# Seven quarter products of h @ W2: where the norm sums, the W2 row pairs and the order of the products are placed

## The edit

Four things are moved. The squares of W2 are spread over four places, the norm of T1 is read ahead of the first two, and the sums over the partitions for W2 and for h are placed behind h tile 4 (was 2) and behind the fifth tile of the first product (was the first). The six pairs are mixed over h tiles 4 to 9 (were 2, 3, 4, 6, 7, 8), each in two parts: the last two of five pieces are split behind the next h tile. Pairs 1, 3 and 5 are loaded into W1 slots that h tiles have used up, the last pair has its own place for the store (`t_late`), and ScalarE's wait for that last store moves to `s_hi`. The product of T4, which needs no sum, is third (was fifth); its result is read by ScalarE, and the sums of h quarters are placed later.

```diff
@@ -156,20 +156,23 @@
 
 SQ1_AT = {0: range(SQ_A, SQ_A + 4), 1: range(SQ_A + 4, SQ_A + 8), 2: range(SQ_A + 8, 2 * FT)}
 W1_AT = {f: range(*v) for f, v in {3: (0, 3), 4: (3, 8), 5: (8, 12), 6: (12, 16)}.items()}
-SQ2_AT = {-1: range(0, 5), 0: range(5, 9), 1: range(9, 12)}
+SQ2_AT = {-1: range(0, 2), 0: range(2, 6), 1: range(6, 9), 2: range(9, 12)}
 SQZ_AT = {6: range(0, 3), 7: range(3, 6), 8: range(6, 8), 9: range(8, 10), 10: range(10, 12), 11: range(12, 14),
           12: range(14, 16)}
-MIX_AT = {2: 0, 3: 1, 4: 2, 6: 3, 7: 4, 8: 5}
-S_AT = {9: 0, 10: 1, 11: 2}
-SZ_AT = {0: 3, 2: 4, 4: 5}
+MIX_0 = 4
+MIX_BUFFERS = {1: (5, 6), 3: (6, 7), 5: (8, 9)}
+BUFFER_SLOTS = (1, 2, 5, 9, 10)
+S_AT = {10: 0, 11: 1}
+SZ_AT = {0: 2, 2: 3, 5: 4, 8: 5}
 
 NZ = 7 * RT
 BANKS = ((0, 1, 2, 3, 4), (0, 1, 2, 3, 4), (5, 6, 0, 1, 2), (3, 4, 5, 6, 0), (1, 4, 5, 6, 4), (2, 3, 0, 1, 6),
          (2, 3, 0, 1, 6))
-SECOND = ("B11", "B21", "T2", "T3", "T4", "T1", "B22")
+SECOND = ("B11", "B21", "T4", "T2", "T3", "T1", "B22")
 STAGED = ("T1", "T3", "T4", "T2", "B22")
 S_ORDER = [(s, i) for i in range(KT) for s in (1, 3, 2)] + [(4, i) for i in range(KT)]
-S4_AT = {10 + 2 * i: i for i in range(KT)}
+Z_SUMS_AT = {5: 4, 7: 5}
+S4_AT = {15 + 2 * i: i for i in range(KT)}
 
 
 def s_at(s, i):
...
@@ -237,7 +240,7 @@
         c = Carve(arena2, A2)
         hT = [c.take(MT * NT * P).rearrange("p (m d) -> p m d", m=MT) for _ in range(2)]
         s23_spare = c.take(4 * RH)
-        t_out = [hT[h][:, MT - 2:MT, :].rearrange("p m d -> p (m d)") for h in range(2)]
+        t_early = [hT[h][:, MT - 2:MT, :].rearrange("p m d -> p (m d)") for h in range(2)]
         c = Carve(arena2, A2)
         x2 = c.take(NT * D, F32).rearrange("p (t f) -> p t f", t=NT)
         yT_hi = c.take(FT * NT * P).rearrange("p (k d) -> p k d", k=FT)
...
@@ -250,8 +253,9 @@
         t_buf = [arena3[:, b * 2 * KT * NH:(b + 1) * 2 * KT * NH].rearrange("p (k h n) -> p k h n", k=KT, h=2)
                  for b in range(2)]
         at = 4 * KT * NH
-        s23 = [arena3[:, at + 4 * RH * k:at + 4 * RH * (k + 1)] for k in range(KT - 2)]
-        s23 += [s23_spare, arena3[:, (SLOTS - 2) * 2048:(SLOTS - 2) * 2048 + 4 * RH]]
+        t_late = [arena3[:, at + 5 * NH * h:at + 5 * NH * (h + 1)] for h in range(2)]
+        s23 = [s23_spare] + [arena3[:, at + 4 * RH * k:at + 4 * RH * (k + 1)] for k in range(KT - 2)]
+        s23 += [arena3[:, (SLOTS - 2) * 2048:(SLOTS - 2) * 2048 + 4 * RH]]
         s23 = [v.rearrange("p (s h d) -> p s h d", s=2, h=2) for v in s23]
         c = Carve(arena3, A3)
         yT_lo = c.take(FT * NT * P).rearrange("p (k d) -> p k d", k=FT)
...
@@ -416,14 +420,17 @@
 
 
         last_w = next(i for i, l in enumerate(loads) if l[:2] == ("split", "W"))
-        buffers = [stage[:, 0, :], stage[:, 1, :]] + extra
+        buffers = [stage[:, 0, :], stage[:, 1, :]] + extra + [slots[:, s, :].bitcast(F32) for s in BUFFER_SLOTS]
         at_buffer, before = [], []
         for i in range(len(loads)):
             b = i % 2
+            if loads[i][0] == "mix" and loads[i][2] // 2 in MIX_BUFFERS:
+                b = MIX_BUFFERS[loads[i][2] // 2][loads[i][2] % 2]
             if i >= last_w:
                 b = (last_w % 2, 1 - last_w % 2, 2, 3, 4, last_w % 2, 1 - last_w % 2, 2)[i - last_w]
             same = [k for k, (b2, _) in enumerate(at_buffer) if b2 == b]
-            at_buffer.append((b, len(same) + 1))
+            pairs = 2 * sorted(MIX_BUFFERS).index(loads[i][2] // 2) + 2 if b >= 5 else 0
+            at_buffer.append((b, pairs or len(same) + 1))
             before.append(same[-1] if same else None)
 
         def loaded(eng, i):
...
@@ -449,13 +456,17 @@
                 return wpd_hi[:, k, :], wpd_lo[:, k, :], PD_
             return w_hi[:, k, :], w_lo[:, k, :], WW_
 
+        def t_out(k):
+            return t_late if k == KT - 1 else t_early
+
         def mix_places(k, i):
 
             even, odd = (buffers[at_buffer[first_mix + 2 * k + j][0]] for j in range(2))
             if i < 2:
                 return (even, odd)[i][:, 0:NH], t_buf[i][:, k, 0, :], t_buf[i][:, k, 1, :]
             n0, n1 = ((4 * NH, 5 * NH), (0, D), (D, 2 * D))[i - 2]
-            return (odd[:, NH:D], even, odd)[i - 2], t_out[0][:, n0:n1], t_out[1][:, n0:n1]
+            o = t_out(k)
+            return (odd[:, NH:D], even, odd)[i - 2], o[0][:, n0:n1], o[1][:, n0:n1]
 
         def s_places(s, k):
 
...
@@ -525,6 +536,10 @@
                 b = at_buffer[i][0]
                 if before[i] is not None:
                     stage_freed(sp, before[i])
+                elif b >= 5:
+                    sp.wait_ge(S_["h_mm"], BUFFER_SLOTS[b - 5])
+                    if k >= 4:
+                        sp.wait_ge(S_["stage_lo"], mixed(k // 2 - 2, 4))
                 elif b >= 2:
                     sp.wait_ge(S_["o_mm"], NT)
                 m = rows(k, nrows[a])
...
@@ -648,10 +663,12 @@
             for k in range(KT):
                 gp.wait_ge(S_["stage_lo"], mixed(k, 4))
                 for h in range(2):
-                    gp.dma_start(t_dram[k, h], t_out[h]).then_inc(S_["t_stored"], 16)
+                    gp.dma_start(t_dram[k, h], t_out(k)[h]).then_inc(S_["t_stored"], 16)
+                if k == KT - 2:
+                    gp.wait_ge(S_["t_stored"], 32 * (KT - 1))
+                    for h in range(2):
+                        gp.memset(hT[h][:, MT - 2:MT, N:NT * P], 0.0).then_inc(S_["h_edge"], 1)
             gp.wait_ge(S_["t_stored"], 32 * KT)
-            for h in range(2):
-                gp.memset(hT[h][:, MT - 2:MT, N:NT * P], 0.0).then_inc(S_["h_edge"], 1)
             for g in range(2, 7):
                 q = STAGED.index(SECOND[g]) * NH
                 gp.wait_ge(S_["z_mm"], RT * (g - 1))
...
@@ -944,8 +962,6 @@
                 link(V.tensor_tensor(even[:, right], odd[:, right], even[:, right], ALU.subtract))
                 link(V.tensor_tensor(odd[:, right], odd[:, right], even[:, left], ALU.subtract))
                 V.tensor_tensor(odd[:, left], odd[:, right], odd[:, left], ALU.subtract).then_inc(S_["w2_mixed"], 1)
-                for i in range(3, 5):
-                    mix_lo(k, i)
 
             def mix_lo(k, i):
 
...
@@ -1042,21 +1058,24 @@
                     dve.wait_ge(S_["h_hi"], i + 1)
                     V.tensor_tensor(hT[1][:, mt, n0:n0 + n], val[:, i % 2, 0:n], hT[0][:, mt, n0:n0 + n],
                                     ALU.subtract).then_inc(S_["h_lo"], 1)
-                if mt == 2:
+                if mt == MIX_0:
                     norms_ready(3)
                     link(V.tensor_scalar(bound[:, W2_:W2_ + 1], norms[:, W2_:W2_ + 1], 2.0, None, ALU.mult))
                     pow2(slice(W2_, W2_ + 1), link, "w2_scaled")
-                if mt in MIX_AT:
-                    mix(MIX_AT[mt])
-                    if MIX_AT[mt] == KT - 2:
-                        b = buffers[at_buffer[first_mix + MT - 1][0]]
-                        dve.wait_ge(S_["stage_lo"], mixed(KT - 2, 4))
-                        V.memset(b[P // 2:P, :], 0.0).then_inc(S_["w2_edge"], 1)
+                if mt == BUFFER_SLOTS[-1] - 1:
+                    dve.wait_ge(S_["h_mm"], BUFFER_SLOTS[-1])
+                    V.memset(buffers[-1][P // 2:P, :], 0.0).then_inc(S_["w2_edge"], 1)
+                if mt - MIX_0 - 1 in range(KT):
+                    for i in range(3, 5):
+                        mix_lo(mt - MIX_0 - 1, i)
+                if mt - MIX_0 in range(KT):
+                    mix(mt - MIX_0)
                 if mt in S_AT:
                     sums_of(S_AT[mt])
 
 
             sums_of(SZ_AT[0])
+            sums_of(SZ_AT[2])
             norms_ready(4)
             zc = slice(Z_, Z_ + 1)
             link(V.scalar_tensor_tensor(bound[:, zc], norms[:, H_:H_ + 1], ipw[:, H_:H_ + 1], norms[:, W2_:W2_ + 1],
...
@@ -1085,23 +1104,21 @@
                                                  ALU.subtract)
                 ins.then_inc(S_["z_lo"], 1)
 
-            sums_of(SZ_AT[2])
-            sums_of(SZ_AT[4])
             for n in range(RT, NZ):
                 g, r = divmod(n, RT)
                 b = bank[BANKS[g][r]]
                 u2, u3 = z_acc[:, 1, r, :], z_acc[:, 1, RT + r, :]
-                if g > 1:
+                if g > 2:
                     dve.wait_ge(S_["z_mm"], n + 1)
-                if g == 2:
+                if g == 3:
                     dve.wait_ge(S_["z_kept"], r + 1)
                     V.tensor_tensor(u2, b, u2, ALU.add).then_inc(S_["z_part"], 1)
-                elif g == 3:
+                elif g == 4:
                     dve.wait_ge(S_["z_part"], r + 1)
                     V.tensor_tensor(u3, b, u2, ALU.add).then_inc(S_["z_part"], 1)
-                elif g == 4:
                     dve.wait_ge(S_["z_part"], RT + r + 1)
-                    z_sum(g, r, u3, b, ALU.subtract)
+                    dve.wait_ge(S_["z_kept"], RT + r + 1)
+                    z_sum(g, r, u3, z_acc[:, 0, RT + r, :], ALU.subtract)
```

(68 more changed lines are left out.)

## The program it belongs to

```python
def _gcn_conv(x, W, b, src, dst, inv_sqrt_deg, n_nodes):
    h = x @ W
    norm = inv_sqrt_deg[src] * inv_sqrt_deg[dst]
    msg = h[src] * norm[:, None]
    out = jax.ops.segment_sum(msg, dst, num_segments=n_nodes)
    return out + b
...
h = _gcn_conv(x, W1, b1, src, dst, inv_sqrt_deg, n)
h = jax.nn.relu(h)
out = _gcn_conv(h, W2, b2, src, dst, inv_sqrt_deg, n)
```

## Baseline

| what | before |
|---|---|
| median of 3 runs | 798.46 us |
| the profiled execution | 796.44 us, its span 794.5 us |
| TensorE busy | 702.3 us (88%) |
| VectorE busy | 435.7 us (55%) |
| ScalarE busy | 329.0 us (41%) |
| h tiles, line 1882 | 864 matmuls, 159.2 us busy |
| quarter products, line 1919 | 630 matmuls, 138.0 us busy |
| granted TensorE clock at 270 to 285 us, 405 to 415 us, 438 to 460 us | 0.71, 0.50, 1.00 |

### Profiler output for the unedited kernel

One profiled execution on the slowest core, in us unless ns is written; L12 is line 12 of the kernel. 1 busy time (PEld: TensorE's weight loads), 2 busy tenths in 40 slices (PEclk: granted clock), 3 DMA queues, 4 the chain that ended last, 5 costly groups with the idle time before them and its releaser, 6 DMA issues.

```text
span 794.5 us, 11108 instructions
## 1 busy us (share of the span) xinstructions
PE 702.3 (88%) x4092; PEld 385.4 (49%) x4092; DVE 435.7 (55%) x873; ACT 329.0 (41%) x638; POOL 123.9 (16%) x162
## 2 busy tenths in 40 slices
PE   4477779999798499999829999999999999989996
PEld 3366555555354255555404444444445578434443
DVE  7488552335531156465789456435876767953122
ACT  5366562664556755764653642211135245200000
POOL 1259950000000000000000000001910010300000
PEclk9797798999899699999969999999999999999999
DMA  4400002253444333333201473212421022011111
GB/s 143 182 5 4 4 3 84 81 160 101 138 146 150 108 120 119 120 120 112 81 0 36 140 266 120 86 45 105 170 62 55 1 89 81 0 54 54 54 53 48
DMA packets 24079, 69.50 MB, mean 87 GB/s; under 512 B 4503, under 2 KB 7319, under 8 KB 24016
## 3 DMA queue, kind: packets, MB, share of 16 engines
q1 hardware_dynamic: 18256, 46.40, 18.1%
q0 software_dynamic: 5760, 22.22, 7.6%
HBM read 55.38 MB, written 12.98 MB: 86 GB/s over the span
## 4 chain that ended last, share of the span: by engine, by line
PE 53%; DVE 16%; ACT 12%; DMA 10%; issue 5%; POOL 2%; SPq 1%; ACTq 0%; DVEq 0%; POOLq 0%
PE psum L1919 17%; PE psum L2009 10%; PE psum L1947 8%; DMA stage<-in_W 7%; PE psum L1882 7%; PE psum L1758 4%; DVE arena L933 3%; PE psum L1679 2%; PE psum L1718 2%; ACT junk L1311 2%; ACT junk L1473 2%; ACT arena L1333 2%; DMA arena<-arena 2%; DVE arena L1187 1%; ACT val L1509 1%
## 5 line engine op out<-in xcount | busy, mean ns | idle before, releaser
L1882 PE MATMUL psum<-arena 128*128 128x417 f16 (+1 forms) x864 | 159.2, 346 | 6.4 <-ACT val L1509 5.1
L1919 PE MATMUL psum<-arena 128*128 128x512 f16 x630 | 138.0, 382 | 0.0
L1882 PEld LDWEIGHTS psum<-arena 128*128 128x128 f16 x864 | 85.5, 99 | 79.4 <-ACT val L1509 5.9
L2009 PE MATMUL psum<-arena 128*128 128x512 f16 (+1 forms) x480 | 105.2, 379 | 0.6 <-DVE arena L1204 0.6
L1919 PEld LDWEIGHTS psum<-arena 128*128 128x128 f16 x630 | 62.1, 99 | 75.0 <-issue 2.1
L1679 PE MATMUL psum<-adj,arena 128*128 128x417 f16 (+3 forms) x480 | 91.0, 350 | 4.6 <-DVE val L1005 4.4
L1947 PE MATMUL psum<-arena,adj 128*128 128x512 f16 (+3 forms) x400 | 87.8, 379 | 0.0
L2009 PEld LDWEIGHTS psum<-arena 128*128 128x128 f16 (+1 forms) x480 | 48.1, 100 | 55.9 <-DVE arena L1204 0.9
L1679 PEld LDWEIGHTS psum<-adj,arena 128*128 128x128 f16 (+1 forms) x480 | 47.5, 100 | 45.4 <-issue 5.0
L1947 PEld LDWEIGHTS psum<-arena,adj 128*128 128x128 f16 (+3 forms) x400 | 40.1, 100 | 44.5
L1267 DVE SCALAR_TENSOR_TENSOR arena<-psum,small,arena 128x512 f32<-128x512 f32 (+1 forms) x40 | 27.6, 746 | 62.0 <-PE psum L2009 46.1
(11 more groups left out here) (278 smaller groups left out, 826.2 us busy)
## 6 DMA issues: line engine op xcount, KB each, us to landing
stage<-in_W SPq DMA_DIRECT2D x32, 384.0 KB, 3.1
stage<-in_W SPq DMA_DIRECT2D x22, 512.0 KB, 3.4
arena<-in_x SPq DMA_DIRECT2D x18, 512.0 KB, 7.7
w_sums_dram<-arena POOLq DMA_DIRECT2D x12, 640.0 KB, 5.9
arena<-w_sums_dram POOLq DMA_DIRECT2D x10, 768.0 KB, 6.5
stage<-in_WT SPq DMA_DIRECT2D x12, 512.0 KB, 3.6
out<-arena POOLq DMA_DIRECT2D x9, 512.0 KB, 2.9
stage<-in_WpdT SPq DMA_DIRECT2D x16, 135.5 KB, 2.1
```

The lines of the kernel that those rows point to most:

```text
L1882: ins = T.matmul(bank[3 * (mt % 2) + j][0:m, 0:n], w1_slot[mt][:, wp, k, 0:m], t1T[tp][:, k, n0:n0 + n], start=(k == 0 and q == 0), stop=( ...
L1919: ins = T.matmul(bank[BANKS[g][r]], first_factor(g, hp, k, r), t_buf[g % 2][:, k, wp, :], start=(k == 0 and q == 0 and not onto), stop=(k ...
L2009: ins = T.matmul(bank[q0 + j][0:m, :], yp[:, k, t * P:t * P + m], wp[:, k, j * 512:(j + 1) * 512], start=(k == 0 and q == 0), stop=(k == F ...
```

## A guess before measuring

TensorE was taken as the limit, but for holes of 28.6 us that ScalarE leaves; less 15 us of waits given back or left, a gain of about 14 us: 784 us, between 772 and 794 us 8 times in 10.

## Timing with the edit

New time over old: 0.9943, so faster.

| | median | runs | ratio to before (95% interval) |
|---|---|---|---|
| before | 798.46 us | 20 | |
| changed | 793.17 us | 20 | 0.9943 (0.9926 to 0.9959) |

A forecast was written before the change was run, and what follows sets the result against it.

The forecast's parts named there:

- holes of 28.6 us: TensorE's idle time ahead of the W2 norm sum (10.91 us), last h tile (2.02) and h norm sum (15.69).
- 8 us of new waits at the last h tiles: TensorE waits again at the last h tiles by about 8 us, the part of ScalarE's lag not absorbed.
- 7 us among the first two products: Waits of about 7 us that stay on TensorE among the first two products.
- both holes: TensorE's holes ahead of the norm sums: W2's 10.91 us should go, h's 15.69 us can be filled.
- ScalarE's turn: Tile, pair's second half, store wait, next pair's third piece: 17 us for pairs 1 to 4, against TensorE's 13.
- 7 us of slack: At the h tiles, about 7 us of slack absorbs part of ScalarE's 16 us lag behind TensorE.
- hardly sooner than before the change: Sums of h quarters start hardly sooner, but the T4 product, 20 us, stands ahead of tiles that need them.

## Looking back

### Why the direction was right and the size wrong

The change made the kernel faster by 0.57%, about 5 us (798.46 to 793.17 us); 14 us were forecast, as holes of 28.6 us in TensorE's time that go, less 8 us of new waits at the last h tiles and 7 us among the first two products.

**The main cause.** The change wins on TensorE and loses most of it on ScalarE. It wins because TensorE no longer stands behind two norm sums: with the sum for W2 put back behind h tile 2 alone the kernel took 812.61 us (20 us more than the changed one, by the ratios), and with the sum for h put back behind the first product tile alone 800.56 us (7 us more). It loses because ScalarE, which reads every h tile, now waits between two tiles until the stored part of a W2 pair has left its place: four waits of 5.7 to 8.4 us, 28.9 us together, where the longest before the change was 0.51 us. With other places for these parts, so that only those four waits are gone, the kernel took 771.62 us: 22 us less than the changed one. That is where the gain went.

**Right: both holes go.** The forecast said that holes of 10.91 and 15.69 us ahead of the norm sums would be removed or filled. In the trace after the change no idle time stands before either sum, and TensorE is 17.6 us ahead at the end of h tile 8. A wait of 3.06 us ahead of h tile 2 went too, which was not forecast.

**Right in kind, wrong in size: ScalarE's turn.** The forecast priced ScalarE's turn (read a tile, finish a pair, wait for its store, third piece of the next pair) at 17 us for each of four pairs, against 13 us of TensorE, a lag of 16 us. Measured, the relus of tiles 6 and 9 start at 314.41 and 368.95 us, 18.2 us apart for each tile, and a tile takes TensorE 12.86 us. Over the four turns from 296.42 us, when tile 5's relu starts, that is 72.5 us against 51.4, a lag of 21.1 us. A fifth turn was overlooked: ScalarE waits 5.47 us for the last pair's load, and h tile 10 lies in the very place that the fifth store empties, so that its relu starts at 386.58 us, 17.6 us after the one before. With it the lag is 25.9 us.

**The step that failed: slack.** The forecast let 7 us of slack, time by which ScalarE can be late while nobody waits, absorb part of the lag, and took the rest as the price, at 8 us (16 less 7 is 9). The runs show hardly any slack. With the four store waits taken away, the relu of h tile 9 started 21.8 us earlier, and the kernel took 22 us less: the price of the lag was 22 us and not 8. (The fifth turn stayed, with 17.0 us, and made TensorE wait for no h tile.) On TensorE some 3 us were absorbed, as the products started 18.5 us earlier (372.55 instead of 391.03 us). The sums of h quarters had no slack at all. They come with and behind the relus of the last two h tiles, on ScalarE and VectorE, and ScalarE's copies, for which the products wait, come behind them. The forecast had them start hardly sooner than before the change. The first of them, now placed behind h tile 10 and not 9, started 13.9 us later (395.78 instead of 381.86 us), and with the store waits gone 22.5 us earlier than that (373.27 us), with the products ending 22.1 us earlier (522.32 instead of 544.44 us).

**Luck at the first product.** The forecast's terms give a lead of 4.9 us there (10.91 and 2.02 less 8), and 4.25 us were measured. Two misses cancel: the lead grew to 17.6 us and not to 10.9, and 13.4 us of it were lost again and not 6.

**Left out: the clock after short waits.** From h tile 1 to the end of the products TensorE's idle time went from 31.7 us (3.06, 10.91, 2.02 and 15.69) to 22.6 us (3.66, 2.33, 3.00, 2.34, 2.85, 3.57, 2.00, 1.39 and 1.41), 9.1 us less. But the stretch became only 3.6 us shorter (316.1 to 312.5 us), so the work between the waits took 5.5 us more. The forecast had nothing for this. In its terms, 28.6 and 3.06 us of waits that go, less 11.3 us ahead of h tiles 9 to 11 and the first product (8 forecast), 6.4 us among the first two products (7 forecast), 4.8 us behind them (none forecast) and 5.5 us of slower work, leave these 3.6 us, give or take a rounding. Two long holes and two short waits were traded for nine short ones, and behind most of these the granted clock is below 1.00 for a while: h tile 9, after a wait of 3.66 us, took 15.54 us at a mean of 0.83, against 12.86 us at 1.00. With the store waits taken away, the stretch from h tile 5 to the end of the products became 21.5 us shorter (261.0 to 239.5 us), 13.6 us of it idle time and 7.9 us faster work. The Trainium skill, "TensorE: Matmul & The Clock Gate", section "What's actually happening", says that the clock is gated to 1.2 GHz or released to 2.4 GHz by how busy the engine has been of late. The mean of 0.83, between the 0.50 of a long hole (405 to 415 us before the change) and the 1.00 of steady work, agrees with that.

**The waits in the products.** The forecast left about 7 us of waits among the first two products; they are 6.4 us there (2.85 and 3.57), and another 4.8 us in the fourth and fifth, which was not foreseen. ScalarE reads the third product now, and it stands in squares that wait for loads. What these last waits cost in time stays open: with VectorE reading that product they went and one of 1.14 us came up ahead of tile 24, and the kernel took 791.22 us, a ratio of 0.9933 (0.9898 to 0.9968) that cannot be told from 0.9943. With the squares placed behind later tiles they went too, but a wait of 10.80 us came up ahead of tile 24, and the kernel took 800.46 us.

**Not shown.** What the new place of the T4 product, the spread squares and the pairs in two parts are worth, each alone, was not run. That short waits slow the work behind them is read from the traces; no run changed the clock alone.

### What to carry to other kernels

When work is put into the gaps of an engine that also feeds the critical one, add up that engine's whole turn, its waits for transfers included, and compare it with the time of the tile that it serves. Slack on the critical engine does not protect what comes later on the feeding engine: follow the lag to the next chain that begins there. A transfer that is waited for right before its place is used again is best given another place: here one more place, that of h tiles still to be written, and a second use of the last pair's own place were worth 22 us. The Trainium skill, "DMA: Bandwidth & Descriptors", section "Rules for kernel authors", says to issue a DMA early, compute, and wait on its semaphore late. The kernel with three places, at 771.62 us, agrees, since the stores are the same in number and size and the waits for them come later.

### What the hardware showed that was not expected

Waits as short as 2 to 4 us were followed by tiles at a lower granted clock: 2.33 us of idle time and then 14.66 us for an h tile at a mean of 0.88, against 12.86 us at 1.00. It does not happen every time: before the change a wait of 3.06 us was followed by a tile of 13.00 us at 1.00. A wait's price, read with the tile behind it, can thus be nearly twice its idle time (2.33 and 1.80 us here).
